# One set of statistics for two normalisations, steps moved, and a merged addition in a vision transformer with experts

### Which function is being tuned?

```python
h = tokens(x, W) + pe                              # (8, 1024, 128)
h = concatenate([cls_tok, h], axis=1)              # (8, 1025, 128)
h = h + attn1(layernorm(h), qkv_w, qkv_b, out_w, out_b)          # 8 heads of 16
r = layernorm(h)                                   # the second block's input; its residual too
x1 = layernorm(r) * ln1_g + ln1_b
...                                                # q, k, v of 8 heads of 16 from x1
x = r + softmax(q @ k.T * 0.25) @ v @ wo
x2 = layernorm(x) * ln2_g + ln2_b
...                                                # router, top 2 of 64 experts with a capacity, moe_out
return h + (x + moe_out)
def layernorm(x): m = mean(x); v = var(x); return (x - m) / sqrt(v + 1e-5)
```

### What was edited?

In the middle slots the statistics of `hb` are taken once. GpSimd works out from them, besides the scale and the shift of the first normalisation, those of the two normalisations in a row; with the first it makes `G` itself, in two passes over the whole tile, and with the second ScalarE makes `N` straight from `hb`, one token block in a piece. The statistics of `G` are gone, and so are norm0a to c. In all slots `N` is made in nine pieces, and q0, k0, q1, k1 take the place of q0, q1, k0, k1. In the middle slots all pieces up to "cc" have earlier steps. Besides, in every head the sums of the softmax and the class token's share of them, until now in a tile `den` of their own, become a 17th column of the values: one addition on VectorE takes the place of two.

```diff
-    "stat0a": 7, "stat0b": 8, "stat0c": 9, "norm0a": 13, "norm0b": 14, "norm0c": 15,
-    "e0": 14, "e1": 15, "stat1a": 16, "stat1b": 17, "stat1c": 18, "norm1a": 22, "norm1b": 23, "norm1c": 25,
-    "nt0": 24, "nt1": 26, "q0": 28, "q1": 29, "k0": 31, "k1": 32, "ntc": 34, "qc": 36, "ck": 38,
+    "stat0a": 7, "stat0b": 8, "stat0c": 9,
+    "e0": 14, "e1": 15, "stat1a": 16, "stat1b": 17, "stat1c": 18,
+    "n1": 22, "n2": 22, "n3": 22, "n4": 23, "n5": 23, "n6": 24, "n7": 24, "n8": 25, "n0": 26,
+    "nt0": 24, "nt1": 26, "q0": 28, "k0": 29, "q1": 31, "k1": 32, "ntc": 34, "qc": 36, "ck": 38,
...
+EARLY = {
+    "n1": 13, "n2": 14, "n3": 15, "n4": 16, "n5": 17, "n6": 18, "n7": 20, "n8": 21, "n0": 22,
+    "nt0": 18, "q0": 20, "k0": 22, "nt1": 23, "q1": 26, "k1": 29, "ntc": 30, "qc": 31, "ck": 34, "cc": 36,
+}
+def step(name, k):
+    return EARLY.get(name, STEP[name]) if k in (1, 2) else STEP[name]
...
-                    pe_.wait_ge(s["normn"], 3 * j + 2 + i)
+                    pe_.wait_ge(s["normn"], NT * j + 4 + 4 * i)
...
-                act.activation(pck[:, h, :], pck[:, h, :], ACT.Exp, scale=SCALE).then_inc(s["pe"], 1)
+                act.activation(Ut[:, :, h, C], pck[:, h, :], ACT.Exp, scale=SCALE).then_inc(s["pe"], 1)
...
-                    normalise(hb[:, w] if a == 0 else G[:, w], N, "abc".index(name[5])).then_inc(s["normn"], 1)
+                    act.activation(N[:, c, :], hb[:, w, c, :], ACT.Identity, bias=sm[:, 3, c:c + 1],
+                                   scale=sm[:, 4, c:c + 1]).then_inc(s["normn"], 1)
...
-                normalise(hb[:, w], G[:, w], "abc".index(name[5])).then_inc(s["normg"], 1)
...
-                dve.tensor_tensor(U[:, w, :, h, :].rearrange("p (j i) e -> p j i e", i=2), v4[:, :, :, 0:C],
-                                  Ut[:, :, h, :].rearrange("p (j i) e -> p j i e", i=2), ALU.add)
-                dve.tensor_tensor(den[:, w, :, h].rearrange("p (j i) -> p j i", i=2), v4[:, :, :, C],
-                                  pck[:, h, :].rearrange("p (j i) -> p j i", i=2), ALU.add).then_inc(s["xfree"], 1)
+                dve.tensor_tensor(Ux[:, :, :].rearrange("p (j i) e -> p j i e", i=2), v4[:, :, :, 0:C + 1],
+                                  Ut[:, :, h, :].rearrange("p (j i) e -> p j i e", i=2), ALU.add).then_inc(s["xfree"], 1)
...
+            def norm_both(z):
+                w = (z.k - 1) % 2
+                link = chain(pool, "bothlink", BOTH_LINKS, 2 * z.pair + (z.k - 1))
+                pool.wait_ge(s["st"], 2 * z.n + 2)
...
+                link(pool.tensor_tensor(v[4], v[1], k[0], ALU.pow))
+                link(pool.tensor_tensor(v[7], v[6], v[4], ALU.mult))
+                pool.tensor_tensor(v[3], v[7], k[4], ALU.mult).then_inc(s["ln"], 2)
+                link(pool.tensor_tensor(v[5], v[2], k[0], ALU.pow))
+                link(pool.tensor_tensor(G[:, w], hb[:, w], v[6].unsqueeze(2).broadcast_to([P, NT, D]), ALU.subtract))
+                pool.tensor_tensor(G[:, w], G[:, w], v[5].unsqueeze(2).broadcast_to([P, NT, D]), ALU.mult
+                                   ).then_inc(s["normg"], 1)
```

More of the change, by code:

```diff
@@ L63 @@
 }
+EARLY = {
[4 more added lines that the diff above has]
+    return EARLY.get(name, STEP[name]) if k in (1, 2) else STEP[name]
 FINISH = ("tv7", "ct0", "ct1", "oc", "o0", "o1")
 EMBED = ("e0", "e1")
-PREPARE = ("nt0", "nt1", "q0", "q1", "k0", "k1", "ntc", "qc", "ck", "cc", "vc", "v0", "v1",
+PREPARE = ("nt0", "q0", "k0", "nt1", "q1", "k1", "ntc", "qc", "ck", "cc", "vc", "v0", "v1",
            "cq0", "cq1", "pt", "co", "cf")
@@ L77, in turns @@
         names += (EMBED if k in (3, 0) else ()) + PREPARE
-    order = [(STEP[n], 1, n) for n in names]
+    order = [(step(n, k), 1, n) for n in names]
     order += [(NC * h + 1, 0, "tm%d" % (h + 2)) for h in range(H) if nxt or h + 2 < H]
@@ L199, in build @@
         U = sb("U", [P, 2, NC, H, C])
-        Ut = sb("Ut", [P, NC, H, C])
-        den = sb("den", [P, 2, NC, H])
+        Ux = sb("Ux", [P, NC, C + 1])
+        rden = sb("rden", [P, NC])
+        Ut = sb("Ut", [P, NC, H, C + 1])
         clc = sb("clc", [P, 2])
@@ L257, in build @@
             xfull xfree stk0 stk1 stk2 stk3 mrow0 mrow1 p1 p1u mr p2 exp av avs pd pe ut
-            st ln lnlink biased hi qclink ohr ohp bd cm ce cmk ctx x2 gd ge rlink consts ohs runlink oh scat sidx gated rden x2g pcs normg normn x2f res resd0 resd1
+            st ln lnlink bothlink biased hi qclink ohr ohp bd cm ce cmk ctx x2 gd ge rlink consts ohs runlink oh scat sidx gated rden x2g pcs normg normn x2f res resd0 resd1
             wa0 wa1 wb0 wb1 bb0 bb1 xi0 xi1 tp xt xh wh ws hp gl yp yo yst0 yst1 done
@@ L261, in build @@
         s = {n: sem("s_" + n) for n in names}
-        LN_LINKS, QC_LINKS, R_LINKS, RUN_LINKS = 6, 7, 10, 10
+        LN_LINKS, BOTH_LINKS, QC_LINKS, R_LINKS, RUN_LINKS = 6, 9, 7, 10, 10
         CONSTS = 26
@@ L509, in prepare @@
                 elif name == "ntc":
+                    pe_.wait_ge(s["normn"], NT * j + NT)
                     mm = pe_.transpose(psX[:, 0:P], N[:, 0, :], ident[:, :])
@@ L623, in pe_slot @@
                             turn_values(z, n, h - 1, "tv%d" % (h - 1))
-                        if z.prev and t == STEP["tv7"]:
+                        if z.prev and t == step("tv7", z.k):
                             turn_values(z, z.n - 1, H - 1, "tv7")
                         for name in FINISH[1:]:
-                            if z.prev and t == STEP[name]:
+                            if z.prev and t == step(name, z.k):
                                 finish(z, name)
                         for name in EMBED + PREPARE:
-                            if name in z.names and t == STEP[name]:
+                            if name in z.names and t == step(name, z.k):
                                 prepare(z, name)
                         for name in ROUTE:
-                            if name in z.names and t == STEP[name]:
+                            if name in z.names and t == step(name, z.k):
                                 route(z, name)
@@ L731, in prepare @@
                 a, w = (z.k + 1) % 4 // 2, (z.k + 1) % 2
-                if name.startswith("norm1"):
+                if name in NORM:
+                    c = int(name[1])
                     act.wait_ge(s["ln"], 2 * z.n + 2 if not z.start else 1)
-                    normalise(hb[:, w] if a == 0 else G[:, w], N, "abc".index(name[5])).then_inc(s["normn"], 1)
+                    act.activation(N[:, c, :], hb[:, w, c, :], ACT.Identity, bias=sm[:, 3, c:c + 1],
+                                   scale=sm[:, 4, c:c + 1]).then_inc(s["normn"], 1)
                     return
@@ L803, in route @@
                 act.activation(dst, src, ACT.Copy).then_inc(s["xfree"], 1)
-            ACT_PREPARE = ("norm1a", "norm1b", "norm1c", "nt0", "nt1", "q0", "q1", "k0", "k1", "ntc", "vc", "v0", "v1", "cq0", "cq1", "cexp", "cf")
+            NORM = ("n1", "n2", "n3", "n4", "n5", "n6", "n7", "n8", "n0")
+            ACT_PREPARE = NORM + ("nt0", "q0", "k0", "nt1", "q1", "k1", "ntc", "vc", "v0", "v1", "cq0", "cq1", "cexp", "cf")
             ACT_ROUTE = ("xa", "xb", "xc", "lga", "lgb", "rexp", "posa", "posb")
@@ L831, in act_slot @@
                             turn_maxima(z, z.n + 1, h + 2 - H, "tm%d" % (h + 2))
-                        for name in ("ct0", "ct1") + (("norm0a", "norm0b", "norm0c") if z.k in (1, 2) else ()):
-                            if z.prev and t == STEP[name]:
+                        for name in ("ct0", "ct1"):
+                            if z.prev and t == step(name, z.k):
                                 finish(z, name)
                         for name in ACT_PREPARE:
-                            if z.nxt and t == STEP[name]:
+                            if z.nxt and t == step(name, z.k):
                                 prepare(z, name)
                         for name in ACT_ROUTE:
-                            if z.prev and z.k in (3, 0) and t == STEP[name]:
+                            if z.prev and z.k in (3, 0) and t == step(name, z.k):
                                 route(z, name)
@@ L906, in split_values, with weigh, statistics @@
                 v4 = xav.rearrange("p (i j e) -> p j i e", i=2, j=4)
-                dve.tensor_tensor(U[:, w, :, h, :].rearrange("p (j i) e -> p j i e", i=2), v4[:, :, :, 0:C],
-                                  Ut[:, :, h, :].rearrange("p (j i) e -> p j i e", i=2), ALU.add)
-                dve.tensor_tensor(den[:, w, :, h].rearrange("p (j i) -> p j i", i=2), v4[:, :, :, C],
-                                  pck[:, h, :].rearrange("p (j i) -> p j i", i=2), ALU.add).then_inc(s["xfree"], 1)
-            def weigh(z, w, h, name):
+                dve.tensor_tensor(Ux[:, :, :].rearrange("p (j i) e -> p j i e", i=2), v4[:, :, :, 0:C + 1],
+                                  Ut[:, :, h, :].rearrange("p (j i) e -> p j i e", i=2), ALU.add).then_inc(s["xfree"], 1)
+            def weigh(z, name):
```

(74 more changed lines are left out.)

4 lines of the change are left out of this document (removed).

### What did one profiled run look like?

How to read it: one execution, slowest core, us unless ns; L and a number is a source line. 1 busy time by engine, 2 the same in 40 slices (tenths; PEclk the granted TensorE clock), 3 DMA queues, 4 the chain that set the end, 5 groups by cost and what they waited for, 6 DMA issues and landing times.

```text
span 2851.9 us, 59587 instructions
## 1 busy us (share of the span) xinstructions
PE 2325.0 (82%) x17992; PEld 1259.4 (44%) x17992; DVE 1900.2 (67%) x4529; ACT 1614.0 (57%) x3289; POOL 729.8 (26%) x1090
## 2 busy tenths in 40 slices
PE   3878999999899999989999998999944999999000
PEld 2323334344333434433343443333423999999000
DVE  2867888887888888787888878788732444444122
ACT  1357777667677766667776666777721444444000
POOL 1152010342401034240103334010243111111766
PEclk9999999999999999999999999999966999999555
DMA  1363202121120212112021211202002555554442
GB/s 36 66 168 86 36 13 49 32 42 37 31 36 13 49 27 40 32 33 35 14 48 25 40 32 30 35 13 43 14 14 75 156 156 156 157 157 141 100 99 66
DMA packets 142013, 173.47 MB, mean 61 GB/s; under 512 B 27831, under 2 KB 101058, under 8 KB 141744
## 3 DMA queue, kind: packets, MB, share of 16 engines
q1 hardware_dynamic: 122288, 122.76, 19.5%
q0 software_dynamic: 19456, 47.37, 6.2%
HBM read 71.26 MB, written 51.91 MB: 43 GB/s over the span
## 4 chain that ended last, share of the span: by engine, by line
PE 42%; issue 30%; POOL 11%; DVE 11%; ACT 3%; SPq 2%; DMA 1%; DVEq 0%; POOLq 0%; ACTq 0%
PE ps L455 10%; PE ps L684 8%; PE psV L482 7%; DVE mxu L890 4%; POOL slots_in L1330 3%; PE ps L674 3%; PE ps L675 2%; PE ps L676 2%; PE psX L516 2%; POOL G L1397 1%; SPq L338 1%; POOL N L1397 1%; POOL sm L1264 1%; PE psX L666 1%; ACT pr L818 1%
## 5 line engine op out<-in xcount | busy, mean ns | idle before, releaser
L890 DVE TENSOR_REDUCE mxu<-ps 128x1 f32<-128x512 f32 x2048 | 1335.3, 683 | 346.1 <-PE ps L455 334.2
L818 ACT ACTIVATE pr<-ps 128x512 f32<-128x512 f32 x2048 | 1114.7, 594 | 396.1 <-PE ps L472 374.6
L455 PE MATMUL ps<-kst,qst 64*128 64x512 f32 x2048 | 821.4, 477 | 30.8 <-DVE mxu L890 10.2
L472 PE MATMUL ps<-qst,kst 64*128 64x512 f32 x2048 | 823.7, 471 | 25.3 <-ACT pr L818 14.8
L482 PE MATMUL psV<-pr,vt 128*32 128x256 f32 x8192 | 682.5, 406 | 7.2 <-ACT avs L727 4.1
L455 PEld LDWEIGHTS ps<-kst,qst 64*128 64x128 f32 x2048 | 336.7, 194 | 378.4 <-DVE mxu L890 276.0
L472 PEld LDWEIGHTS ps<-qst,kst 64*128 64x128 f32 x2048 | 335.4, 191 | 46.5 <-ACT pr L818 34.0
L482 PEld LDWEIGHTS psV<-pr,vt 128*32 128x32 f32 x8192 | 165.7, 110 | 371.4 <-issue 249.3
L1302 POOL TENSOR_TENSOR Ut<-vcb,pck 128x128 f32<-128x128 f32 x128 | 51.3, 410 | 853.6 <-ACT pck L711 837.5
L684 PE MATMUL ps<-ctxT,pr 128*128 128x128 f32 x2048 | 238.9, 275 | 0.0
L684 PEld LDWEIGHTS ps<-ctxT,pr 128*128 128x128 f32 x2048 | 236.1, 192 | 1.4
(11 more groups left out here) (222 smaller groups left out, 2592.1 us busy)
## 6 DMA issues: line engine op xcount, KB each, us to landing
qst<-qh SPq DMA_DIRECT2D x256, 64.0 KB
kst<-kh SPq DMA_DIRECT2D x256, 64.0 KB
slots_in<-G POOLq DMA_DIRECT2D x64, 256.0 KB, 5.0
N<-slots_in SPq DMA_DIRECT2D x64, 256.0 KB, 4.3
nT<-in_w SPq DMA_DIRECT2D x64, 256.0 KB, 4.4
ctxT<-in_w SPq DMA_DIRECT2D x64, 256.0 KB, 2.7
slots_out<-hb POOLq DMA_DIRECT2D x64, 256.0 KB, 3.8
qst<-ql SPq DMA_DIRECT2D x128, 64.0 KB
```

Source lines behind the costliest of these rows:

```text
L455: pe_.matmul(ps[:, 3 + u % 3, :], qst[half, h // 2, c * P:(c + 1) * P], kst[half, h // 2, 512 * i:512 * i + 512], start=True, stop=True).t ...
L472: pe_.matmul(ps[:, u % 3, :], kst[half, h // 2, c * P:(c + 1) * P], qst[half, h // 2, 512 * i:512 * i + 512], start=True, stop=True).then_ ...
L818: act.activation(pr[:, t % 4, 512 * i:512 * i + 512], ps[:, (2 * t + i) % 3, :], ACT.Exp, scale=SCALE).then_inc(s["exp"], 1)
L890: dve.tensor_reduce(mxu[:, w, h, c, i:i + 1], ps[:, 3 + u % 3, :], AX_X, ALU.max).then_inc(s["p1u"], 1)
```

### What were the times without the change?

| | before |
|---|---|
| median of 3 runs | 2860.93 us (2856.0 to 2861.32) |
| profiled execution, its own time | 2853.66 us |
| span of the profiled execution | 2851.9 us |
| mean granted TensorE clock | 0.917 of full speed |
| busy TensorE / VectorE / ScalarE / GpSimd | 82% / 67% / 57% / 26% |
| chain that ended last, by engine | PE 42%, issue 30%, POOL 11%, DVE 11%, ACT 3% |

### What happened to the run time?

The edit saved 1.5% of the run time.

The changed kernel takes 2815.71 us (median of 4 runs, 2814.98 to 2822.44) against 2861.12 us before: 45.4 us less, a ratio of 0.9847 with a 95% interval of 0.9832 to 0.9862. The forecast was 2831 us, between 2805 and 2854.

What follows compares the result with a forecast made beforehand. No engine had much room, TensorE being busy 118.7 of 130 us. Normalisation blocks and statistics gave 29 us, additions 7, together 36; less 6 for the next limit, 30 us were forecast: 2831 us, between 2805 and 2854.

Steps and rivals of the forecast that it cites:

- cost TensorE some 0.4 us each: Middle slots: each of three removed blocks of three normalisations delays TensorE some 0.4 us by holding up an exponential.
- The other three blocks, spread over nine steps: Middle slots: spreading the three remaining blocks of normalisations over nine steps also saves TensorE some 0.4 us a block.
- The earlier turns of the one PSUM bank: Earlier steps could make pieces queue for the bank psX, ending slower; slower had chance 0.09, shared with the clock.
- Statistics: Middle slots: nine statistics removed from VectorE, 2.5 us a slot, half counted as gain, 1.2 us.
- Additions: One VectorE addition of 0.163 us removed in each of 128 heads, 20.9 us, a third counted, 7 us.
- off the path: Two added GpSimd passes of about 2.1 us per middle slot cost nothing; GpSimd is busy 11.7 of 130 us.
- The clock: Denser work could lower middle slots' clock from 0.99 to 0.95, costing some 20 us; slower 0.09, shared with bank queueing.

### Why the forecast held, and why its sum did not

**The main cause.** The gain is mainly work that no longer stands ahead of the exponentials on ScalarE. With nine normalisations a middle slot put back there, in three blocks of three in the steps 13 to 15, the changed kernel with its pieces at the old late steps went from 2808.6 to 2853.4 us: 44.8 us, about as much as the whole measured gain of 45.4 us. With nine statistics put back on VectorE instead, it took 2823.4 us, 14.7 us more. The two together come to 59.5 us, and taking the work away had brought 2863.1 - 2808.6 = 54.5 us. The put-back blocks are charged 3.7 us too much, since they waited 7.7 us in all for GpSimd's scale and those of the kernel before only 4.0 us. The changed kernel, with its earlier places, is some 7 us slower than the one with the late steps.

**The step that failed: "cost TensorE some 0.4 us each" for a block of normalisations.** The prediction took the price from one matmul that waited 0.42 us for an exponential. That wait is not the price. In a step with a block ScalarE sets the pace: 1.26 us of normalisations and 1.06 us of exponentials (overlapping a little) make 2.11 us, and without the block the step takes 1.27 to 1.37 us. So a block costs 0.74 to 0.84 us; and the first one costs more, since it also waits for the scale: its step took 2.76 us before and 1.23 us without it. Put back, the three blocks made the steps 13 to 15 of a slot 3.57 us longer. They made the steps behind them longer too, by the clock: in six of eight middle slots a part of the steps 16 to 21 ran at 1.2 GHz, and these steps took 9.54 us in place of 8.15 us, which is 1.0 us a slot in the mean. The whole middle slot grew by 5.06 us, 4.6 us without the longer wait for the scale, where the prediction had 1.2 us for these three blocks. Why the matmul's wait is so much shorter than the growth of its step is not shown. The rows that would have given the price stand in the trace of the kernel before: behind one such block the pairs of exponentials start 2.11 us apart (at 290.20 and 292.31 us), beside some 1.3 us in a plain step.

**The other three blocks, spread over nine steps: the early steps bring nothing.** The prediction gave this 1.2 us a slot too. With the pieces that make `N` early, one to a step, and all else late, a middle slot took 114.07 us, with all of it late 113.91 us. The early pieces wait in step 13 for the scale and stretch the next steps: the steps 13 to 21 take 2.1 us more, and the steps 22 to 27, where the pieces had stood among other work, 2.0 us less. The late steps themselves have the nine pieces less bunched than the three blocks before, and there the steps 22 to 27 took 11.13 us against 11.95 us before: up to 0.8 us a slot may be due to that, and no run separates it.

**The earlier turns of the one PSUM bank: a small loss, its cause open.** The prediction named pieces that queue for this bank as the way to a slower kernel. With all pieces at the late steps the kernel took 2808.6 us, in the early ones 2815.7 us, and its middle slots 113.91 and 115.26 us. The sum did not count that; the work taken away weighs several times as much. That queueing for the bank makes the loss is not shown. It can be the clock: the early places have 5.2 us at 1.2 GHz in a mean middle slot and the late ones 3.4 us, and slots without any such time took 112.9 us (one slot) and 112.7 us (the mean of four).

**Statistics.** Counted with half of their 2.5 us, 10 us in all; 14.7 us measured by putting them back, 9 us of it in the steps 16 to 21 that hold or follow them. Right, as far as these runs can tell.

**Additions.** Counted with a third, 7 us. Put into the kernel before by itself the merged addition took 2857.7 us, a ratio of 0.9987 (0.9973 to 1.0000), and middle slots of 119.87 us against 119.92. Whether there are a few microseconds in it stays open; in the trace they do not show.

**GpSimd's passes: "off the path".** No run isolates them. By the medians the work put back accounts for the whole 54.5 us (59.5 us less the 3.7 us of longer waits), which leaves no cost of theirs to be seen, as forecast. One of them does hold VectorE, as the last section tells.

**The clock: the other way round.** The prediction feared that denser work would bring the clock of the middle slots from 0.99 down to 0.95. The 0.99 was that of one window of 130 us, longer than a middle slot (119.9 us in the mean). Over the eight middle slots the mean was 0.96 before and 0.98 after, so the clock rose and is part of the gain. In the kernel before a part of the steps 16 to 21 ran at 1.2 GHz in five of the eight middle slots, and these steps took 10.31 us there, against 8.74 us in the other three; after the change no middle slot has that in these steps. An estimate of the share: among the middle slots of one kernel, over all eight kernels, each microsecond at 1.2 GHz goes with 0.36 us more of slot. A mean middle slot had 8.9 us of it before and 5.2 us after, which makes 1.3 of the 4.7 us by which it became shorter.

So 30 us were forecast and 45 measured because one term, the blocks, was counted at a quarter of its price, and what the sum had too much, the spreading that brought nothing and the places that cost some 7 us, made up for only a part of it. That the errors went against each other, and that the range reached down to 2805 us, is why the time lies inside it; this part is luck. The Trainium skill, "Perfetto Trace Analysis", section "Identifying the Most-Contended Engine", says to take the engine with the highest occupancy first (TensorE aside, which it judges by other measures). Here ScalarE was busy for 88.7 of 118.3 us in one middle slot and VectorE for 97.4 us, and yet the work taken from ScalarE (4.4 us a slot) was the dearer by three to one over that taken from VectorE (2.5 us a slot); the measurement decides. The Trainium skill, same page, section "Optimizing Scalar/DVE Operations", says that ScalarE or VectorE can cause bubbles on other engines without being saturated, and that breaking up instructions may then let work finish sooner. The runs agree in kind, though here a block of instructions was spread and none was broken up: nine single normalisations cost 2.66 us a slot and three blocks of three 5.06 us.

### What carries over to other kernels?

In a loop whose engines hand tiles round through a few buffers, price a block of foreign work by the length of the step that holds it, against a plain step, and not by the wait that some consumer shows: 2.11 against 1.3 us here, where the wait was 0.42 us. What one engine can take up in a step for nothing is its idle time in a plain step (0.2 to 0.3 us on ScalarE here, so one normalisation of 0.49 us nearly fits and three don't). Read the granted clock over every stretch of a kind and not in one window: one window said 0.99 here, and the eight middle slots had 0.93 to 0.99. When a change mixes less work with new places, time the less work at the old places too: here that was the faster kernel.

### What did the runs show of the hardware?

VectorE's subtraction `pck`, of 128x8 elements, has a median of 0.16 us; in every middle slot of the changed kernel one of the eight stood for 1.54 to 1.83 us. The timeline of the changed kernel (GpSimd's second pass over `G`, and VectorE):

```profile
279.20 1.36 DVE L896 TENSOR_REDUCE mxu<-ps 128x1 f32<-128x512 f32 x2
...
279.88 2.11 POOL L1299 TENSOR_TENSOR G<-G,sm 128x1152 f32<-128x1152 f32 x1
...
280.47 1.55 DVE L905 TENSOR_TENSOR pck<-mxu,mr 128x8 f32<-128x8 f32 x1
...
281.94 3.07 DVE L896 TENSOR_REDUCE mxu<-ps 128x1 f32<-128x512 f32 x5
```

It ends at 282.02, 0.03 us after GpSimd's pass (281.99). Its two inputs lie in SBUF. The statistics that were put back run at full speed beside the same pass; they have one input there (VectorE and GpSimd in that kernel):

```profile
279.64 0.68 DVE L1129 BATCH_NORM_STATS2 spare<-hb 128x6 f32<-128x128 f32 x3
279.67 2.12 POOL L1302 TENSOR_TENSOR G<-G,sm 128x1152 f32<-128x1152 f32 x1
```

The Trainium skill, "SBUF — State Buffer", section "SBUF: two separate sides", has this as a lock of a port that the two engines share, taken by a VectorE operation with two SBUF inputs against a GpSimd operation that reads SBUF. The traces agree: with the late steps the subtraction came just ahead of the pass and took 0.15 to 0.28 us, in the kernels with a normalisation a step it came behind its start and took 1.47 us or more, in all eight middle slots. The cost was hardly to be seen: in the kernel with only the normalisations early, the step with the wait and the two after it (16 to 18) were together 0.4 us longer than with the late steps, the normalisations in them included (4.46 against 4.05 us). In the changed kernel VectorE caught up with five maxima in a row.

GpSimd's power of 128x9 elements takes 1.81 us, where its multiplications of the same size take 0.2 us. It stands between the statistics and the first normalisation, and so in the wait for the scale.

TensorE's granted clock fell from 2.4 to 1.2 GHz behind the blocks on ScalarE: with the three blocks put back TensorE was busy for 5.96 of 7.40 us in the steps 13 to 15 of the third slot, in the last of which the clock fell, and seven of the eight middle slots had time at 1.2 GHz in the steps 13 to 21. With the same nine normalisations one to a step none had.
